# Second pass of a fused AdaLN block: output projection of the four token blocks in one step, norm chain and h2 conversion at other steps, the gate transposes inside an expert unit, the six products of a unit in one run

## What was changed

For TensorE, in each step:

- The weighted values of step s-1 come first, the transposed scores right behind them, and then the six products of the expert unit without a break. Before, the weighted values stood inside the unit.
- In step 1 the four small gate transposes stand behind the fourth product of the unit, no longer behind the sixth.
- In step 2 the transposes of the normalised input stand ahead of the unit.
- The output projection of all four token blocks stands in step 11, two blocks to a bank. Before, three stood in step 11 and one in step 12. VectorE adds two blocks at a time, and takes the mean squares in step 11 instead of step 12.
- The transposes of h2 stand in step 13 instead of 14. ScalarE's scaled rows that feed them stay in step 13, behind its two instructions for unit 13.
- The parts of h2 (high by ScalarE, low by VectorE) are made in two halves: one in step 14, one in step 0 of the next round. Before, three blocks were made in step 15, ahead of the last probabilities on ScalarE, and one in step 0.

```diff
-H2_AT = (15, 15, 15)
+H2_AT = 14
@@ vector @@
             def output_step(b, s):
-                if s in (11, 12):
+                if s == 11:
                     dve.wait_ge(x2_loaded.sem, x2_loaded.at(b, 16))
-                    for j in (0, 1, 2) if s == 11 else (3,):
-                        dve.wait_ge(wo_done.sem, wo_done.at(b, j + 1))
-                        dve.tensor_tensor(x2[:, j, :], ps[:, A_BANK + WO_AT[j], 0:D], x2[:, j, :], ALU.add) \
-                            .then_inc(x2_done.sem, 1)
-                if s == 12:
+                    for h in range(2):
+                        dve.wait_ge(wo_done.sem, wo_done.at(b, h + 1))
+                        dve.tensor_tensor(x2[:, 2 * h:2 * h + 2, :],
+                                          ps[:, A_BANK + WO_AT[h], :].rearrange("p (j d) -> p j d", j=2),
+                                          x2[:, 2 * h:2 * h + 2, :], ALU.add).then_inc(x2_done.sem, 1)
                     mean_squares(b, 2, x2)
...
                     if experts and s == 0:
-                        h2_low(b - 2, NT - 1)
-                    for j in [j for j, at in enumerate(H2_AT) if at == s] if output else ():
-                        h2_low(b - 1, j)
+                        h2_low(b - 2, 1)
+                    if output and s == H2_AT:
+                        h2_low(b - 1, 0)
@@ scalar @@
-            def h2_high(b, j):
-                act.wait_ge(h2t_done.sem, h2t_done.at(b, j // 2 + 1))
-                act.wait_ge(moe_done.sem, moe_done.at(b - 1, CH + 2 * (j + 1)))
-                if j % 2:
-                    act.wait_ge(h2t_lo.sem, h2t_lo.at(b, j))
...
+            def h2_high(b, h):
+                act.wait_ge(h2t_done.sem, h2t_done.at(b, h + 1))
+                act.wait_ge(moe_done.sem, moe_done.at(b - 1, CH + 4 * (h + 1)))
+                act.activation(h2_p[0][:, :, h * D:(h + 1) * D], halves(A_BANK + H2T_AT[h]), ACT.Copy) \
+                    .then_inc(h2t_hi.sem, 1)
...
                     if experts and s == 0:
-                        h2_high(b - 2, NT - 1)
-                    for j in [j for j, at in enumerate(H2_AT) if at == s] if output else ():
-                        h2_high(b - 1, j)
+                        h2_high(b - 2, 1)
...
                     if attention and s >= TRANSPOSED_FROM:
                         probabilities(b, s - TRANSPOSED_FROM)
+                    if output and s == H2_AT:
+                        h2_high(b - 1, 0)
@@ tensor @@
-                if s == 14:
+                if s == 13:
                     pe.wait_ge(h2_done.sem, h2_done.at(b, NT))
...
                 for s in range(ROUND):
                     parts = [(s, part) for part in range(3)] if experts else []
-                    for i in SCORES_AT[s] if attention else ():
+                    if attention and s > TRANSPOSED_FROM:
+                        weighted_values(b, s - TRANSPOSED_FROM - 1)
+                    if attention and s >= TRANSPOSED_FROM:
+                        scores_t(b, s - TRANSPOSED_FROM)
+                    for i in SCORES_AT[s][:1] if attention else ():
                         scores(b, i)
-                        for part in parts[:2]:
-                            experts_part(b - 2, *part)
-                        parts = parts[2:]
-                    if attention and s >= TRANSPOSED_FROM:
-                        i = s - TRANSPOSED_FROM
-                        scores_t(b, i)
-                        for part in parts[:1]:
-                            experts_part(b - 2, *part)
-                        parts = parts[1:]
-                        if i:
-                            weighted_values(b, i - 1)
+                    if first and s == 2:
+                        first_step(b + 1, s, attention, output)
                     for part in parts:
                         experts_part(b - 2, *part)
-                    if experts and s in (0, 1):
-                        gates(b - 2, s)
-                    if first:
+                        if s == 1 and part[1] == 1:
+                            gates(b - 2, 1)
+                    for i in SCORES_AT[s][1:] if attention else ():
+                        scores(b, i)
+                    if experts and s == 0:
+                        gates(b - 2, 0)
+                    if first and s != 2:
                         first_step(b + 1, s, attention, output)
```

More of the change, by code:

```diff
@@ L820, in pass_two @@
                                       signal("o2_lo", ND))
-    wo_done, x2_done, h2_done = signal("wo2_done", NT), signal("x2_done", NT), signal("h2_done", NT)
-    h2t_done, h2t_hi, h2t_lo = signal("h2t_done", 2), signal("h2t_hi", NT), signal("h2t_lo", NT)
+    wo_done, x2_done, h2_done = signal("wo2_done", 2), signal("x2_done", 2), signal("h2_done", NT)
+    h2t_done, h2t_hi, h2t_lo = signal("h2t_done", 2), signal("h2t_hi", 2), signal("h2t_lo", 2)
     gt_done, gt_kept = signal("gt_done", 1), signal("gt_kept", 1)
@@ L832, in pass_two @@
     S_BANK, MOE_BANK, PV_BANK, A_BANK = 0, 2, 4, 5
-    XT_AT, Q_AT, DN_AT, K_AT, V_AT, WO_AT = (2, 0), (1, 0), 2, (1, 2), (0, 1, 2, 0), (1, 2, 0, 1)
+    XT_AT, Q_AT, DN_AT, K_AT, V_AT, WO_AT = (2, 0), (1, 0), 2, (1, 2), (0, 1, 2, 0), (1, 2)
     H2T_AT, GATE_AT = (2, 0), 1
@@ L942, in mean_squares @@
                     else:
-                        dve.wait_ge(x2_done.sem, x2_done.at(b, j + 1))
+                        dve.wait_ge(x2_done.sem, x2_done.at(b, j // 2 + 1))
                     dve.tensor_tensor_reduce(hn[:, j, :], src[:, j, :], src[:, j, :], 1.0 / D, RMS_EPS, ALU.mult,
@@ L1001, in inverse_sums, with h2_low @@
                 dve.reciprocal(l_t[:, t, cols], l_t[:, t, cols]).then_inc(recip_done.sem, 1)
[L1003 to L1007, removed]
+            def h2_low(b, h):
+                dve.wait_ge(h2t_hi.sem, h2t_hi.at(b, h + 1))
+                tok = slice(h * D, (h + 1) * D)
+                low_part(h2_p[1][:, :, tok], halves(A_BANK + H2T_AT[h]), None, h2_p[0][:, :, tok], h2t_lo)
             def gates_step(b, s):
@@ L1134, in first_step @@
                         act.wait_ge(dn_done.sem, dn_done.at(b, 1))
-                        act.wait_ge(wo_done.sem, wo_done.at(b - 3, NT))
+                        act.wait_ge(wo_done.sem, wo_done.at(b - 3, 2))
                         act.activation(dn_p[0], ps[:, A_BANK + DN_AT, :], ACT.Identity, bias=b_dn[:, 0:1]) \
@@ L1181, in output_step @@
                     scaled_rows(b, 2, x2, h2_done)
-            def h2_high(b, j):
-                act.wait_ge(h2t_done.sem, h2t_done.at(b, j // 2 + 1))
-                act.wait_ge(moe_done.sem, moe_done.at(b - 1, CH + 2 * (j + 1)))
-                if j % 2:
-                    act.wait_ge(h2t_lo.sem, h2t_lo.at(b, j))
-                act.activation(h2_p[0][:, :, j * P:(j + 1) * P],
-                               ps[:, A_BANK + H2T_AT[j // 2], j % 2 * D:(j % 2 + 1) * D]
-                               .rearrange("p (t n) -> p t n", t=ND), ACT.Copy).then_inc(h2t_hi.sem, 1)
+            def h2_high(b, h):
[3 more added lines that the diff above has]
+                    .then_inc(h2t_hi.sem, 1)
             def gate_logits(b):
@@ L1398, in output_step @@
             def output_step(b, s, first, attention):
[L1399 to L1406, removed]
-                            if first:
[L1408 to L1413, removed]
-                if s == 14:
+                if s == 11:
+                    pe.wait_ge(o_hi.sem, o_hi.at(b, ND))
+                    pe.wait_ge(o_lo.sem, o_lo.at(b, ND))
+                    pe.wait_ge(lg_done.sem, lg_done.at(b - 1, 1))
+                    if first:
+                        pe.wait_ge(v_kept.sem, v_kept.at(b + 2, 4))
+                    for j in range(NT):
+                        tok, h = slice(j * P, (j + 1) * P), j // 2
+                        last = split_products(pe, ps[:, A_BANK + WO_AT[h], j % 2 * D:(j % 2 + 1) * D],
+                                              lambda t: o_p[0][:, t, tok], lambda t: o_p[1][:, t, tok],
+                                              lambda t: wo_p[0][:, t, :], lambda t: wo_p[1][:, t, :], ND)
+                        if j % 2:
+                            last.then_inc(wo_done.sem, 1)
+                if s == 13:
                     pe.wait_ge(h2_done.sem, h2_done.at(b, NT))
-                    pe.wait_ge(x2_done.sem, x2_done.at(b, NT))
+                    pe.wait_ge(x2_done.sem, x2_done.at(b, 2))
                     for j in range(NT):
                         for t in range(ND):
-                            at = (j % 2 * ND + t) * P
+                            at = (t * 2 + j % 2) * P
                             last = pe.transpose(ps[:, A_BANK + H2T_AT[j // 2], at:at + P], hn[:, j, t * P:(t + 1) * P],
@@ L1426, in gates @@
                 if s == 0:
-                    pe.wait_ge(h2t_lo.sem, h2t_lo.at(b, NT))
+                    pe.wait_ge(h2t_lo.sem, h2t_lo.at(b, 2))
```

(25 more changed lines are left out.)

## What the kernel has to compute

```python
h = layernorm(x) * (1 + ca) + sa
x = x + ga * causal_attention(h)            # 16 heads of 16, rotary, W_O          (pass one)
h = layernorm(x) * (1 + cb) + sb            # xf in the kernel                     (pass two from here)
g = rmsnorm(h, gamma1)
q = g @ Wq + bq;  k, v = split((g @ Wdown + bdown) @ Wup + bup)
# "bthd,btgd->bthg": at each token the 16 heads attend to one another
out = softmax(q k^T / 4 over heads) @ v
y = h + (out @ Wo + bo)                     # x2 in the kernel
h2 = rmsnorm(y, gamma2)
gate = softmax(h2 @ Wg + bg)                # 8 experts
y = y + sum_e gate_e * (h2 @ We[e])
x = x + gb * y
```

## The kernel as it stood

| | |
|---|---|
| time, median of 3 runs | 2412.55 us (2412.53 to 2424.36) |
| the profiled execution | 2421.93 us, span 2420.1 us |
| busy in the span: PE, DVE, ACT, POOL | 85%, 66%, 46%, 30% |
| window 1600 to 1700 us (pass two): PE, DVE, ACT, POOL busy | 90.53, 68.98, 53.04, 43.40 us |
| granted TensorE clock in that window | 0.93 |
| window 1500 to 2200 us, PE waiting for ACT probs (L1353) | 31.8 us, 9 times, longest 3.5 |
| the same, PE waiting for DVE acc (L1453) | 21.0 us, 10 times, longest 2.1 |
| the same, first product of the output projection (L91) | 13.3 us, 10 times, longest 1.4 |
| the same, PE waiting for DVE neg_max (L1323) | 7.4 us, 20 times, longest 0.5 |

### Profiler output for the unedited kernel

One profiled execution on the slowest core, in us unless ns is written; L12 is line 12 of the kernel. 1 busy time (PEld: TensorE's weight loads), 2 busy tenths in 40 slices (PEclk: granted clock), 3 DMA queues, 4 the chain that ended last, 5 costly groups with the idle time before them and its releaser, 6 DMA issues. The chain is left out here.

```text
span 2420.1 us, 38696 instructions
## 1 busy us (share of the span) xinstructions
PE 2064.9 (85%) x14332; PEld 1406.7 (58%) x14332; DVE 1599.2 (66%) x3270; ACT 1105.4 (46%) x2194; POOL 733.3 (30%) x764
## 2 busy tenths in 40 slices
PE   3799999999999999996057888889888899888986
PEld 2566665666666666654045666666666566666664
DVE  5576777777777777764545667776776777676552
ACT  0354454444445444443034545454545555454432
POOL 2112222222222222211101144433334443334345
PEclk8799999999999999998566889998888999888898
DMA  2233333332333333332345324444433434443321
GB/s 58 62 91 99 99 92 94 90 90 83 84 90 87 85 99 99 96 87 45 80 121 120 87 78 112 101 106 121 116 79 83 113 100 115 121 110 73 73 58 37
DMA packets 206028, 219.85 MB, mean 91 GB/s; under 512 B 38968, under 2 KB 145848, under 8 KB 205840
## 3 DMA queue, kind: packets, MB, share of 16 engines
q1 hardware_dynamic: 196880, 208.47, 34.3%
q10 hardware_dynamic: 8960, 8.91, 1.3%
HBM read 56.25 MB, written 25.26 MB: 34 GB/s over the span
## 5 line engine op out<-in xcount | busy, mean ns | idle before, releaser
L346 DVE TENSOR_REDUCE neg_max<-ps 128x1 f32<-128x512 f32 (+3 forms) x704 | 441.3, 632 | 296.8 <-PE ps L479 292.5
L418 ACT ACTIVATE probs<-ps 128x512 f32<-128x512 f32 (+1 forms) x704 | 387.5, 559 | 498.7 <-PE ps L479 483.4
L479 PE MATMUL ps<-mask_b,ident_b 128*128 128x128 bf16 (+2 forms) x1408 | 362.3, 257 | 0.0
L504 PE MATMUL ps<-q_st,k_st 128*128 128x512 f32 (+3 forms) x1024 | 342.1, 385 | 3.8 <-DMA q_st<-neg_max_t 2.8
L491 PE MATMUL ps<-k_st,q_st 127*128 127x512 f32 (+3 forms) x1024 | 331.5, 376 | 15.2 <-DMA k_st<-e_hi 8.3
L1453 PE MATMUL ps<-we_hi,h_hi 128*128 128x512 f32 x512 | 241.0, 471 | 36.6 <-DVE acc L1043 35.3
L491 PEld LDWEIGHTS ps<-k_st,q_st 127*128 127x128 f32 x1024 | 177.8, 196 | 115.4 <-DVE neg_max L346 72.1
L1252 POOL TENSOR_TENSOR res<-res,scaled 128x256 f32<-128x256 f32 x192 | 143.2, 746 | 324.6 <-ACT scaled L1210 315.4
L479 PEld LDWEIGHTS ps<-mask_b,ident_b 128*128 128x128 bf16 x1408 | 137.2, 97 | 156.2 <-issue 87.1
L1453 PE MATMUL ps<-we_hi,h_lo 128*128 128x512 f32 x512 | 227.7, 445 | 0.0
L1167 ACT ACTIVATE probs<-ps 128x512 f32<-128x512 f32 x256 | 138.9, 596 | 180.6 <-PE ps L1353 180.6
(11 more groups left out here) (193 smaller groups left out, 4227.8 us busy)
## 6 DMA issues: line engine op xcount, KB each, us to landing
q_st<-e_hi SPq DMA_DIRECT2D x128, 128.0 KB, 2.6
k_st<-e_hi SPq DMA_DIRECT2D x128, 128.0 KB, 2.7
q_stage<-q_hi SPq DMA_DIRECT2D x64, 256.0 KB, 4.0
k_stage<-t_hi SPq DMA_DIRECT2D x64, 256.0 KB, 5.7
shared<-shared SPq DMA_DIRECT2D x128, 128.0 KB, 3.7
x_in<-in_L_attn_x_dram ACTq DMA_DIRECT2D x16, 512.0 KB, 3.9
k_st<-e_lo SPq DMA_DIRECT2D x64, 128.0 KB, 2.9
q_st<-e_lo SPq DMA_DIRECT2D x64, 128.0 KB, 2.8
```

Source lines behind the costliest of these rows:

```text
L346: dve.tensor_reduce(neg_max[:, width - 1, 4 * g + h:4 * g + h + heads], ps[:, S_BANK + s % 2, 0:heads * width * P] .rearrange("p (h n) -> ...
L418: act.activation(probs[:, first:first + heads * width * P], ps[:, ST_BANK + n % 2, 0:heads * width * P], ACT.Exp, scale=SCALE) \
L479: return pe.matmul(dst.rearrange("p (h n) -> p h n", h=heads)[:, :, first:first + P], ident_b[:, :], mask_b[:, which:which + 1, :].broadca ...
L504: pe.matmul(dst[:, k * cols:(k + 1) * cols], k_st[0:M_ROW + 1, 4 * g + h + k, kb * P:(kb + 1) * P], q_st[0:M_ROW + 1, 4 * g + h + k, kb * ...
```

## Expected

TensorE, busy nine tenths of a 71.6 us round, was taken to set the pace. Terms of 0.6 + 0.8 + 2.0 + 0.7 + 0.5 - 1.6 = 3.0 us a round, some 45 us over 15 rounds, gave 2368 us, range 2325 to 2415.

## On the chip

Change in run time: -1.0%.

The changed kernel takes 2390.5 us (median of 4 runs, 2389.27 to 2394.63) against 2416.39 us before (median of 4, 2412.53 to 2424.36). The ratio is 0.9895 with a 95% interval of 0.9875 to 0.9915: 26 us faster. The profiled execution took 2391.25 us, its span is 2389.4 us.

What follows compares the result with a forecast made beforehand.

Steps and rivals of the forecast that it cites:

- the 2.1 us wait for the expert sum: TensorE's 2.10 us wait in pass two; earlier gate transposes and input transposes were to cut it by about 0.8 us.
- The 3.5 us wait for the last probabilities: TensorE's 3.54 us wait in pass two; it was to move mostly to the gate product, with 0.6 us gained.
- VectorE's 3.62 us of norm work: Norm work that VectorE did ahead of h2 and the last probabilities; still to be finished before h2's second half.
- The 2.5 us stall of the h2 transposes: Transposes a step earlier wait for 0.84 us of scaling and 1.70 us of rows, hidden in VectorE's slack before the gate.
- VectorE's chain holds the gate product: Step 0's gate product needs h2's second half, which VectorE makes only after norm work, mean squares, a copy and first maxima.
- The order of steps 1 and 2: Earlier gate transposes and input transposes on TensorE: about 0.8 us less wait, and 2 us from its slow stretch going.
- Unbroken units: Expert units on TensorE: about 0.2 us saved in each of seven steps, 1.4 us, half given back at the output projection.
- 0.5 us in step 5: TensorE's score wait in step 5 was to yield 0.5 us a round.
- The slow clock, 2.0 us gained and 1.6 lost: TensorE's clock: slow stretch after the expert sum wait gone in perhaps two rounds of three; longer slow behind the gate.
- 3.0 us a round over 15 full rounds: Sum of the terms for a round of pass two, giving some 45 us over 15 full rounds.
- a third slow stretch behind the stall of step 13: Slower case: 3 us more slow clock, VectorE's chain delayed, other stretches staying, about 2435 us; chance of slower 0.12.

## Review

### Why the prediction was right in direction and range, and too high in gain

The forecast was 2368 us with a range of 2325 to 2415 us, so a gain of 45 us. The kernel took 2390.5 us against 2416.39, a gain of 26 us (ratio 0.9895, 0.9875 to 0.9915). The main cause of the gain is the order of the transposes in steps 1 and 2 on TensorE: the gate transposes two products earlier, and the input transposes ahead of expert unit 2. Put into the kernel before by itself, with nothing else changed, this order gives 2387.93 us, ratio 0.987 (0.9838 to 0.9901), which is the whole gain. It is enough for the gain, but not the only way to most of it: the changed kernel without this order still has a ratio of 0.9923 (0.9898 to 0.9948). By itself it turns the 2.1 us wait for the expert sum into one of 1.33 us, and the stretch behind it runs at the full 2.4 GHz (granted clock 1.00) where it ran at about half (0.56). Slow clock falls from 12.29 to 6.83 us a round.

The clock is the larger share of this. The round fell by 2.85 us. TensorE's waits are 0.60 us shorter, and at half speed 5.46 us less slow clock are worth 2.73 us. The two make 3.33 us, so 0.49 us are left over, within the 1 us to which such a split is good. The Trainium skill, "TensorE: Matmul & The Clock Gate", Terms, counts the loss in the same way, as the slow time times one less the share of pulses that pass, which is a half here; the trace agrees to within these 0.49 us.

- **The 3.5 us wait for the last probabilities would mostly move to the gate product, 0.6 us gained.** It moved whole, and nothing was gained: 2.52 us stand before the h2 transposes and 1.07 us on average before the gate product, 3.59 in all against 3.53. The forecast also carried over VectorE's 3.62 us of norm work. The four instructions took 1.66 to 2.11 us, because they now run after GpSimd's work and not beside it; what used up the time saved there isn't shown. The kernel that has the two other parts of the change but leaves the h2 work and the output projection where they were took 2382.05 us, ratio 0.9845 (0.9829 to 0.9861), faster than the full change although TensorE still waits 2.9 us a round for the last probabilities. So moving them gave 13 us alone, through less slow clock (7.85 us a round) and not through shorter waits, and cost 8 us beside the other parts (12 by the ratios).
- **The 2.5 us stall of the h2 transposes would hide in slack.** Right. With the transposes a step later, as before, the stall is gone, the gate product waits 3.33 instead of 1.07 us, and the kernel takes 2388.2 us, the same within 3 us. Its ten steady rounds are 0.77 us longer each, with 15.02 us of slow clock; the rest of the span makes up for it.
- **VectorE's chain holds the gate product.** Right. With the input norm's mean squares moved behind the low part of h2, that wait fell from 1.07 to 0.53 us. That kernel took 2355.62 us, 35 us less than the changed one, and most of this is the clock: slow for 6.83 instead of 11.95 us a round.
- **The order of steps 1 and 2: 0.8 us of wait and 2.0 us of slow clock.** Right in mechanism and size for this part alone: 2.85 us a round measured against 2.8. Of the ten rounds, the eight that had a second slow stretch all lost it. Inside the full change the part is worth much less: taken out again, the kernel takes 2397.76 us, 7 us more, and the two intervals overlap.
- **Unbroken units, 1.4 us with half given back at the output projection, and 0.5 us in step 5.** The trace shows each: TensorE's own time is 2.0 us a round lower (1.4 forecast), the output projection waits 2.06 instead of 1.36 us, and the step 5 wait fell by 0.53. But with the other parts in place they are worth nothing. With the units broken again and all else of the change kept, the kernel takes 2390.45 us. TensorE works 2.3 us a round longer, and the clock is slow for 6.83 instead of 11.95 us, half of which difference, 2.6 us, comes back.
- **The slow clock, 2.0 us gained and 1.6 lost.** Net 0.4 was forecast, 0.17 us came (12.29 to 11.95 us slow). In the changed kernel a long slow stretch of 10.2 us stands behind the gate product in one round and, in most cases, behind the h2 transposes in the next (granted clock 0.56 from 1755.61 to 1766.30 us), and there 3.4 us more behind the output projection.
- **3.0 us a round over 15 full rounds.** This is the step that missed the total. The round fell by 2.81 us, close to the sum, but the 3.5 us wait stands in 12 rounds only, those in which all five stages run. Fifteen were counted, which is 9 of the 19 us missing. Ten of the twelve gave 28.1 us; all that comes ahead of them 3.0 us; the last 237 us nothing. That is 30.7 us between the two profiled executions, and 26 between the medians, as the profiled one of the kernel before was 5.5 us slower than its median.

That the sum came so near was in part luck. Of the waits 1.2 us net were forecast and 0.7 came, of TensorE's own time 1.4 and 2.0, of the clock 0.4 and 0.17: the misses cancel.

A second error lies under the sum: it added the parts as if they were independent. Alone the order of the transposes, the moved h2 work and the unbroken units give 30, 13 and 10 us, 53 in all, and together 26. The shortfall is in the clock: alone the three change the slow time by -5.46, -4.44 and +2.39 us a round, worth 3.75 us in all, and together by -0.34, worth 0.17. The length of the waits doesn't tell the slow time. Four kernels have waits between 7.0 and 7.3 us a round. The one with the order of the transposes alone, the changed one with its units broken and the changed one with the mean squares moved have slow clock of 6.83 us each, and the changed kernel 11.95. With the h2 transposes a step later the waits are shorter, 6.84 us, and slow clock is 15.02. Why the changed kernel stands apart isn't settled by these runs: with its units broken it joins the others, but so it does with unbroken units and the mean squares moved. In the Trainium skill, "TensorE: Matmul & The Clock Gate", What's actually happening, the window over which TensorE's activity is watched is "free-running". By that, where a wait falls in time would matter; that fits the 2.06 us wait at the output projection of the changed kernel, behind which the clock fell in the round at 1742.86 us and not in the one at 1675.18, but no run here moved a wait in time alone.

The way that was named for a slower kernel, a third slow stretch behind the stall of step 13, came in part: there is a stretch behind the h2 transposes, in about every other round, but slow clock in all did not grow (12.29 to 11.95 us a round).

### What to carry to other kernels

Count TensorE's waits together with the slow clock behind them, and ask of each wait whether shortening it a little keeps the clock up: in the kernel before, taking the 2.1 us wait to 1.33 us was worth 2.8 us a round, most of it clock, and beside the other two parts the same edit gave 7 us in all, within the noise. A wait of 3.5 us that was taken off one instruction's path came back before two others at the same length in all (3.59 us). Gains on TensorE's own time and gains on its waits don't add while the clock follows both, so time each part alone and also the whole without it. In a pipelined loop multiply the gain of a round by the number of rounds in which every stage runs.

### What the runs showed of the hardware

The same VectorE instruction, two SBUF inputs of 128x256 and an SBUF output, takes 946 ns beside GpSimd's elementwise instructions and 477 ns without them. Its line over ten rounds, minimum, median and maximum in ns, in the kernel before and in the changed one:

```profile
L963 DVE SCALAR_TENSOR_TENSOR xf<-xf,rstd,mod_bc x40: 939/946/1020, 1487.8 to 2128.9; 128x256 f32<-128x256 f32 x40
```

```profile
L963 DVE SCALAR_TENSOR_TENSOR xf<-xf,rstd,mod_bc x40: 472/477/923, 1489.6 to 2105.7; 128x256 f32<-128x256 f32 x40
```

The median over ten rounds is 476 to 480 ns in five of the six kernels with the moved h2 work and 946 to 950 ns in the four without it. The sixth, with the h2 transposes a step later, has both: 30 of its 40 instructions fall beside GpSimd's work and have a median of 947 ns, the other ten have 472. So it is what GpSimd does at the time and not the place in the program. In the kernel before, GpSimd adds and multiplies from 1771.16 to 1776.18 us, over the whole of the 3.62 us; in the changed kernel its last such instruction ends at 1761.66 us and VectorE starts at 1762.41. The Trainium skill, "SBUF — State Buffer", SBUF: two separate sides, has VectorE and GpSimd lock a shared port pair for a whole instruction when VectorE has two SBUF inputs and GpSimd reads SBUF; the trace agrees in that VectorE's instruction takes about twice as long beside such work.

A turn into or out of the expert products costs TensorE about 0.1 us at full clock, by an estimate from two steps. In the kernel before, a step with transposed scores, weighted values and a unit split in two took 2.95 us (1762.33 to 1765.28 us); with the unit whole it took 2.75 us (1732.15 to 1734.90 us of the changed kernel), with the same products and two such turns fewer. Another such step before took 3.16 us (1748.61 to 1751.77 us). Its scores took 0.86 us instead of 0.66, and ScalarE's probabilities ended at 1748.75 us, inside them.
